# Attention b: the older head's key-major logits in front of the newer head's query-major logits

**Profile.** The page is one execution under the profiler, slowest core; times in us unless marked ns, Lnnn a source line. Parts: engine busy times, 40 slices in busy tenths (PEclk is TensorE's granted clock), DMA queues, the critical chain, the costliest instruction groups (busy, mean ns, idle before and its releaser), DMA issues.

```text
span 1002.9 us, 19265 instructions
## 1 busy us (share of the span) xinstructions
PE 800.0 (80%) x5477; PEld 623.3 (62%) x5477; DVE 661.3 (66%) x3039; ACT 425.4 (42%) x910; POOL 414.9 (41%) x420
## 2 busy tenths in 40 slices
PE   2666740999999699899989899898998678999900
PEld 2444530999999456665656566565665567999800
DVE  3677661484564778888788979797875363444466
ACT  1332310444344155555555555555555333344313
POOL 7547675385564201004040321314032276555556
PEclk9868755899999599999999999999999898999955
DMA  2311115577775522212323231312210565777453
GB/s 66 106 39 44 38 44 174 183 227 238 245 233 195 168 85 84 75 54 95 96 80 99 61 122 43 122 47 88 65 44 14 178 207 173 234 239 232 144 163 99
DMA packets 80776, 123.96 MB, mean 124 GB/s; under 512 B 12384, under 2 KB 51296, under 8 KB 80672
## 3 DMA queue, kind: packets, MB, share of 16 engines
q1 hardware_dynamic: 60352, 57.66, 18.7%
q10 hardware_dynamic: 11232, 46.17, 14.7%
q0 software_dynamic: 9088, 18.89, 5.4%
HBM read 84.83 MB, written 37.85 MB: 122 GB/s over the span
## 4 chain that ended last, share of the span: by engine, by line
PE 64%; DVE 18%; issue 8%; POOL 3%; DMA 3%; ACT 2%; SPq 1%; ACTq 0%; DVEq 0%; POOLq 0%
PE bank L1474 14%; PE bank L1483 13%; PE bank L1570 7%; PE bank L1543 7%; PE bank L1555 6%; DVE masked L1223 4%; PE bank L1379 3%; PE bank L1387 3%; PE bank L1559 2%; PE bank L1465 2%; POOL xg L380 2%; DVE l_st L870 2%; PE bank L1420 1%; ACT arena L701 1%; DVE z_st L870 1%
## 5 line engine op out<-in xcount | busy, mean ns | idle before, releaser
L1223 DVE CUSTOM_DVE_ANT_0 masked<-bank,mask 128x512 bf16<-128x512 f32 (+3 forms) x512 | 223.0, 487 | 63.8 <-PE bank L1543 62.7
L701 ACT ACTIVATE arena<-bank 128x512 f32<-128x512 f32 (+1 forms) x392 | 200.5, 528 | 137.0 <-PE bank L1559 122.5
L701 ACT ACTIVATE scratch<-bank,arena 128x256 f32<-128x256 f32 x312 | 123.5, 474 | 171.3 <-PE bank L1474 164.6
L1543 PE MATMUL bank<-k_alone,q_stack 128*128 128x512 f32 (+3 forms) x512 | 175.5, 388 | 9.9 <-DMA k_alone<-k_rows 5.1
L1555 PE MATMUL bank<-q_stack,k_alone 128*128 128x512 f32 (+3 forms) x512 | 157.8, 350 | 4.6 <-ACT arena L701 2.5
L380 POOL DMA_INDIRECT xg<-H,slot x128 | 124.4, 972 | 89.4 <-DVE slot L982 54.3
L1483 PEld LDWEIGHTS bank<-arena,scratch 128*128 128x128 f32 x1248 | 151.6, 192 | 4.1
L1474 PE MATMUL bank<-arena 128*128 128x256 f32 x624 | 153.5, 390 | 0.0
L1483 PE MATMUL bank<-arena,scratch 128*128 128x128 f32 x1248 | 151.8, 275 | 0.0
L389 POOL DMA_INDIRECT yg<-arena,dest x104 | 100.4, 966 | 92.0 <-DVE row_share L1100 71.3
L1474 PEld LDWEIGHTS bank<-arena 128*128 128x128 f32 x624 | 116.4, 197 | 13.7 <-issue 0.2
(11 more groups left out here) (213 smaller groups left out, 1098.6 us busy)
## 6 DMA issues: line engine op xcount, KB each, us to landing
arena<-in_experts ACTq DMA_DIRECT2D x78, 578.0 KB, 3.9
arena<-xg SPq DMA_DIRECT2D x78, 132.0 KB, 3.1
q_stack<-q_rows SPq DMA_DIRECT2D x32, 256.0 KB, 2.6
k_alone<-k_rows SPq DMA_DIRECT2D x128, 64.0 KB, 2.5
yl<-yg SPq DMA_DIRECT2D x24, 256.0 KB, 3.6
k_rows<-parts SPq DMA_DIRECT2D x24, 256.0 KB, 2.4
q_rows<-parts SPq DMA_DIRECT2D x24, 256.0 KB, 2.2
xg<-pad_rows SPq DMA_DIRECT2D x16, 132.0 KB, 2.8
```

Of the source, the lines that this page charges most:

```text
L701: return nc.scalar.activation(out_, in_, fn, **kw).then_inc(S[name], 1)
L1223: nc.vector.tensor_tensor_reduce(out=masked[:, done[0] % 2, 0:m], in0=src[:, c:c + m], in1=mask[:, L - m:L], scale=1.0, scalar=NEG, op0=AL ...
L1543: ins = nc.tensor.matmul(ASK[u][:, c0:c0 + (qt + 1) * P], q_stack[:, n % RK, qt * P:(qt + 1) * P], k_alone[:, n % RK, h % 4, 0:(qt + 1) * ...
```

**Timings so far.**

| | before |
|---|---|
| time, median of 3 (us) | 1007.96 |
| profiled execution, time (us) | 1004.67 |
| its span (us) | 1002.9 |
| TensorE matmul busy (us, share) | 800.0 (80%) |
| VectorE busy | 661.3 (66%) |
| ScalarE busy | 425.4 (42%) |
| GpSimd busy | 414.9 (41%) |
| chain of waits: TensorE / VectorE | 64% / 18% |
| mean granted TensorE clock | 0.905 |

**Computes.**

```python
B, T, D = x.shape
H, Dh = (NUM_HEADS, DIM_HEAD)
q = (x @ Wq.T).reshape(B, T, H, Dh).transpose(0, 2, 1, 3)
k = (x @ Wk.T).reshape(B, T, H, Dh).transpose(0, 2, 1, 3)
v = (x @ Wv.T).reshape(B, T, H, Dh).transpose(0, 2, 1, 3)
scale = Dh ** (-0.5)
logits = jnp.einsum('bhqd,bhkd->bhqk', q, k) * scale
causal_mask = jnp.triu(jnp.ones((T, T), dtype=bool), k=1)
neg = -jnp.finfo(logits.dtype).max
logits = jnp.where(causal_mask, neg, logits)
attn = _softmax(logits, axis=-1)
out = jnp.einsum('bhqk,bhkd->bhqd', attn, v)
out = out.transpose(0, 2, 1, 3).reshape(B, T, D)
return out @ Wo.T
```

**Change tried.** In each of a step's three units the call of `pairs` for head s - 6 now stands in front of the call of `logits` for head s. The operations, their operands and their semaphores are the same.

```diff
--- before.py
+++ after.py
@@ -1622,10 +1622,10 @@
                     pe.wait_ge(S["max_spread"], at("max_spread", n, 2))
                     turn(spread, 5, "max_turned", n, ("max_in_q", n, 1))
                 for u in range(3):
+                    if 0 <= s - LAG < NHEADS:
+                        pairs(s - LAG, u)
                     if 0 <= s < NHEADS:
                         logits(s, u)
-                    if 0 <= s - LAG < NHEADS:
-                        pairs(s - LAG, u)
                 if 0 <= b + 1 < B:
                     if r == 9:
                         pe.wait_ge(S["l2_normed"], at("l2_normed", b + 1, T))
```

**Forecast.** The prediction took TensorE to bound attention b, with no operation added or removed. Its terms, about 4 plus about 3 minus 2 us, summed to about +5 us (0.5%): 1012.5 us predicted, range 1005 to 1020 us.

**Outcome.** Run time went up by 1.1%.

The kernel became slower: 1019.1 us, the median of 3 runs (1018.38 to 1020.67), against 1007.96 us (1007.59 to 1008.05). The ratio is 1.0109, with a 95% interval of 1.0086 to 1.0131, so 11.1 us.

A forecast was written before the change was run, and what follows sets the result against it.

The forecast's parts named there:

- After a values group the third pair unit stalls on ScalarE, about 4 us.: Attention b, behind values groups: without a logits unit ahead, the pair waits about 0.15 us for its bank, at most 32 times.
- The last logits unit of each step ends later, and VectorE's side jobs stand behind its maxima, about 3 us.: Attention b, step ends: logits end about 0.5 us later; half of some 14 TensorE waits for VectorE jobs grow by 0.4 us.
- Logits' waits for the maxima shrink, minus 2 us.: Attention b: logits' waits for hmax, 1.8 us on weight loads, shrink and ScalarE gets its first tile sooner; minus 2 us.

**Why the prediction was wrong.**

The forecast was slower, by 4.5 us, with a range of 1005 to 1020 us. The time was 1019.1 us, 11.1 us more: the direction was right, and the forecast cost less than half of the measured one. That the time still lies in the range is luck, since the largest cost, the lower clock, wasn't in the sum.

The main cause of the measured outcome is that TensorE's clock fell more often. A head's query-major and key-major logits are each computed in three parts, here called logits units and pair units. In the one step in four that follows the values products, a pair unit now stands ahead of the first logits unit. VectorE, which has run out of work there, starts on the maxima about 0.35 us later; its jobs behind them end later by as much, and TensorE's long waits for them grow from 2.10 to 2.58 us and from 1.74 to 2.21 us. Behind such idle stretches TensorE's clock fell to 1.2 GHz nine times in attention b, against twice in the profile of before. With the logits put back in front in just these steps, the kernel took 1004.8 us. With the idle stretches filled by six products of no use each, and nothing else changed, it took 1008.4 us instead of 1019.1: 10.7 us of the changed kernel's time was the low clock, or rather more, as the products also cost 1.4 us where there was little or no wait to fill. The new order at full clock, with both kernels filled, cost 3.0 us. The kernel before lost something to its falls as well: filled in the same way it took 1005.5 us against 1008.4 beside it. So the 11 us are about 3 from the order itself and about 8 (10.7 less 2.9) from more time at the low clock.

- **"After a values group the third pair unit stalls on ScalarE, about 4 us."** This failed. The pairs' waits for ScalarE were 2.5 us before and 2.3 us after. The forecast held ScalarE's start fixed and moved only TensorE's unit, though the row of those exponentials in the trace of before shows ScalarE idle for 0.17 us just ahead of them, waiting for the first pair unit. In fact both moved: counted from the start of the values products, the exponentials began at 2.96 us instead of 3.19, and the third pair unit at 3.70 instead of 3.93.
- **"The last logits unit of each step ends later, and VectorE's side jobs stand behind its maxima, about 3 us."** The mechanism was right: the transposes' waits grew for each of the four VectorE jobs that they wait for (11.8 to 14.7, 10.7 to 13.6, 4.9 to 8.2, 0 to 2.7 us), 11.8 us in sum, more than the 3 us taken for them: 25 waits grew by 0.4 to 0.5 us, and not 7 by 0.4. Yet at full clock the whole change came to 3.0 us, so most of this is won back between the waits, a gain that the forecast didn't have and whose source wasn't tried apart. The place was misread in part: for the two longest waits it isn't the end of each step that counts, but VectorE's start behind a values group.
- **"Logits' waits for the maxima shrink, minus 2 us."** They did shrink, on the matmuls from 3.4 us to 0.7, but in their place the pairs, now in front, waited 2.1 us for the subtraction into q_stack, where they had not waited before. The net gain is 0.6 us. ScalarE got its first tile sooner, and no gain from that is seen.
- **The missing step.** The sum took every duration at full clock, without a reason. The trace of before had two stretches of 60 us at a granted clock of 0.97, each with a fall behind a wait of 2.09 us, and the forecast let these same waits grow without asking what that does to the clock. This missing term is the largest of the outcome, about 8 of the 11 us.

By the Trainium skill, "TensorE: Matmul & The Clock Gate", section "HAM oscillation — how this bites in real kernels", the penalty is the throttled time times one half. An estimate by it, from the granted clock of the six stretches of 60 us from 380 to 740 us (0.97 and five times 0.94 after, twice 0.97 and four times 1.00 before), is 19.8 us after and 3.6 us before. The distances between the starts of neighbouring values groups, set against those of the filled kernels, give 12.9 and 2.2 us, and filling the idle stretches gained 10.7 and 2.9 us. The measurement decides: for the changed kernel the rule gives too much. A likely reason, not tested, is that TensorE would have waited for VectorE in part of the slow time anyway.

**What to carry to other kernels.**

When two orders on the busiest engine look the same in the middle of a run, look at the step behind the longest foreign job: the engine that is starved there starts as late as what stands ahead of its input, and carries that delay to its next meeting with the busiest engine. Before sizing a wait of TensorE that grows, look in stretches of 2 us at the granted clock behind it; where waits of the same length are already followed by a fall now and then, longer ones may be followed by it more often, and that may cost more than the wait. Filling such a stretch with products of no use tells the two costs apart; here it was worth 10.7 us in the one kernel and about 3 in the other. Such products cost time themselves where there is no wait to fill (2.4 us in the kernel before), so the kernel before should be run with them too.

**What the runs showed of the hardware.**

- The length of the idle stretch alone doesn't settle whether the clock falls. In the kernel before, waits of 2.10 us at 505.6, 560.7 and 615.8 us were followed by a clock of 1.00, and those of 2.09 us at 477.5 and 670.9 us by one of 0.5. In the changed kernel the clock fell behind the 2.21 us waits at 421.5, 538.1 and 596.4 us, but not behind those of 2.20 and 2.21 us at 655.8 and 713.8 us; it fell behind each of the six of 2.56 to 2.58 us. With pairs first in only the steps behind values groups, it fell behind three waits of 2.52 us (451.9, 626.3 and 684.8 us) and not behind two others (511.4 and 569.0 us). With pairs first in all the other steps, it fell behind waits of only 1.84 us at 420.6 and 642.5 us, and not behind one of 2.20 us at 477.9 us.
- Seven falls of the changed kernel cost 1.05 to 1.26 us each, by the distance between the starts of two neighbouring values groups, with the fall and in the same kernel filled.
- With the clock down throughout, the four transposes took 1.08 us instead of 0.63. Two of the nine falls (behind the waits at 624.7 and 682.8 us) lasted about twice as long as the others and cost 2.24 and 2.29 us; what told them apart isn't seen in the records read here.
- With three quarters of the change in, the kernel took 1004.8 us, ratio 0.9975 (0.9956 to 0.9995), with four falls in its profile against two in that of before: pairs first is no loss away from the values groups.
